# Layer-norm sums of x and x*x on GpSimd in float32, one float32 matmul placed after the first half of the keys

### What is the reference?

```python
x = x + attn(layernorm(x), Mq, Mk, Mv)          # 8 heads, softmax over axis=2 of (B, H, i, j)
x = x + ffn(layernorm(x), W, Wp, bp, sim, ...)  # base matmul + gated low-rank term

def layernorm(x, eps=1e-5):
    m = mean(x, -1); v = var(x, -1)
    return (x - m) / sqrt(v + eps)
```

### What was edited?

GpSimd squares x in float32 and adds up both x and the squares over the eight tiles, to one tile of 512 columns (`pc`: 256 of sums, 256 of sums of squares); `var2` is now the second half of `pc`. TensorE sums both over the partitions in one float32 matmul of 512 columns, which comes after the first half of the keys and not before it. In VectorE's order the softmax sums, the read of the first keys and the first scaled values come before the variance. ScalarE takes six exponentials, where it took four, before the second norm's activations.

```diff
-TURNS = ("ST", "K0", "K1", "Q0", ...
+TURNS = ("K0", "ST", "K1", "Q0", ...
...
-        xsq = S("xsq", [128, DT * 256], BF16)
+        xsq = S("xsq", [128, 1024], F32)
...
-        pc = S("pc", [128, 256], F32)
+        pc = S("pc", [128, 512], F32)
...
-        var2 = S("var2", [128, 256], F32)
+        var2 = pc[:, 256:512]
...
                 e.wait_ge(d_xo, 4 * b + 2)
+                if b == 0:
+                    e.wait_ge(d_pp, 8)
+                else:
+                    e.wait_ge(g_ln, n)
+                e.tensor_tensor(xsq[:], xx[:, 0:1024], xx[:, 0:1024], op=ALU.mult
+                                ).then_inc(g_ln, 1)
+                e.tensor_tensor(pa[:], xx[:, 0:512], xx[:, 512:1024], op=ALU.add
+                                ).then_inc(g_ln, 1)
+                e.wait_ge(g_ln, n + 2)
+                e.tensor_tensor(pb[:], xsq[:, 0:512], xsq[:, 512:1024], op=ALU.add
+                                ).then_inc(g_ln, 1)
+                e.wait_ge(d_xo, 4 * b + 4)
+                e.wait_ge(g_ln, n + 3)
+                e.tensor_tensor(xsq[:], xx[:, 1024:2048], xx[:, 1024:2048], op=ALU.mult
+                                ).then_inc(g_ln, 1)
+                e.tensor_tensor(pa[:], pa[:], xx[:, 1024:1536], op=ALU.add
+                                ).then_inc(g_ln, 1)
+                e.wait_ge(g_ln, n + 4)
+                e.tensor_tensor(pb[:], pb[:], xsq[:, 0:512], op=ALU.add
+                                ).then_inc(g_ln, 1)
+                e.wait_ge(g_ln, n + 5)
+                e.tensor_tensor(pa[:], pa[:], xx[:, 1536:2048], op=ALU.add
+                                ).then_inc(g_ln, 1)
+                e.wait_ge(g_ln, n + 6)
+                e.tensor_tensor(pb[:], pb[:], xsq[:, 512:1024], op=ALU.add
+                                ).then_inc(g_ln, 1)
+                e.wait_ge(g_ln, n + 7)
                 if b:
-                    e.wait_ge(p_st, b)
-                else:
-                    e.wait_ge(d_pp, 8)
-                e.tensor_tensor(xsq[:, 0:1024], xx[:, 0:1024], xx[:, 0:1024],
-                                op=ALU.mult).then_inc(g_ln, 1)
-                e.tensor_tensor(pa[:], xx[:, 0:512], xx[:, 512:1024],
-                                op=ALU.add).then_inc(g_ln, 1)
-                e.wait_ge(d_xo, 4 * b + 4)
-                e.tensor_tensor(xsq[:, 1024:2048], xx[:, 1024:2048], xx[:, 1024:2048],
-                                op=ALU.mult).then_inc(g_ln, 1)
-                e.tensor_tensor(pb[:], xx[:, 1024:1536], xx[:, 1536:2048],
-                                op=ALU.add).then_inc(g_ln, 1)
-                e.wait_ge(g_ln, n + 4)
-                e.tensor_tensor(pa[:], pa[:], pb[:], op=ALU.add).then_inc(g_ln, 1)
-                e.wait_ge(g_ln, n + 5)
-                e.tensor_tensor(pc[:], pa[:, 0:256], pa[:, 256:512], op=ALU.add
+                    e.wait_ge(a_r2, b)
+                e.tensor_tensor(pc[:, 0:256], pa[:, 0:256], pa[:, 256:512], op=ALU.add
+                                ).then_inc(g_ln, 1)
+                e.wait_ge(g_ln, n + 8)
+                e.tensor_tensor(pc[:, 256:512], pb[:, 0:256], pb[:, 256:512], op=ALU.add
                                 ).then_inc(g_ln, 1)
...
-                for d in range(DT):
-                    e.wait_ge(g_ln, 6 * b + (1 if d < 4 else 3))
-                    e.matmul(out[:, 256:512], onesb[:], xsq[:, d * 256:(d + 1) * 256],
-                             start=(d == 0), stop=(d == DT - 1))
-                e.wait_ge(g_ln, 6 * b + 6)
-                e.matmul(out[:, 0:256], ones32[:], pc[:], start=True, stop=True
+                e.wait_ge(g_ln, 10 * (b + 1))
+                e.matmul(out[:], ones32[:], pc[:], start=True, stop=True
                          ).then_inc(p_st, 1)
...
             def slot(t):                    # TensorE
                 scores(t, 0)
+                keys(t, 0)
                 statistics(t)
-                keys(t, 0)
                 scores(t, 1)
                 output(t, 0, 2)
...
             def slot(t):                    # VectorE
-                variance(t)
-                sums(t)
-                scale_values(t, 0)
-                keys(t, 0)
+                sums(t)
+                keys(t, 0)
+                scale_values(t, 0)
+                variance(t)
                 scale_values(t, 1)
...
-                exps(t, 0, 4)
+                exps(t, 0, 6)
                 second_norm(t)
-                exps(t, 4, 3)
+                exps(t, 6, 1)
```

More of the change, by code:

```diff
@@ L88, in unlay @@
     return yb.reshape(128, 8, 8, 256).transpose(1, 3, 2, 0).reshape(C, D)
-TURNS = ("ST", "K0", "K1", "Q0", "Q1", "U0", "U1", "U2", "U3", "V0", "V1", "P0", "P1",
+TURNS = ("K0", "ST", "K1", "Q0", "Q1", "U0", "U1", "U2", "U3", "V0", "V1", "P0", "P1",
          "V2", "V3", "R1", "R2", "G", "F0", "F1", "F2", "F3")
@@ L157, in build_program @@
         identb = S("identb", [128, 128], BF16)
-        onesb = S("onesb", [128, 128], BF16)
         ones32 = S("ones32", [128, 128], F32)
@@ L416, in gpsimd_prog @@
                 xx = x2[b % 2]
-                n = 6 * b
+                n = 10 * b
                 e.wait_ge(d_xo, 4 * b + 2)
-                if b:
-                    e.wait_ge(p_st, b)
-                else:
-                    e.wait_ge(d_pp, 8)
-                e.tensor_tensor(xsq[:, 0:1024], xx[:, 0:1024], xx[:, 0:1024],
-                                op=ALU.mult).then_inc(g_ln, 1)
-                e.tensor_tensor(pa[:], xx[:, 0:512], xx[:, 512:1024],
-                                op=ALU.add).then_inc(g_ln, 1)
@@ L683, in slot @@
                 ffn(t, 3)
-            e.wait_ge(d_c, 4)
+            e.wait_ge(d_c, 3)
             keys(-1, 0)
@@ L758, in vector_prog @@
             e.memset(ones32[:], 1.0 / 1024.0).then_inc(d_c, 1)
-            e.memset(onesb[:], 1.0 / 1024.0).then_inc(d_c, 1)
             e.memset(gd[:], 0.0).then_inc(d_c, 1)
@@ L812, in variance @@
                 e.wait_ge(d_m, b + 1)
-                e.tensor_tensor(var2[:], m2[:], m2[:], op=ALU.mult).then_inc(d_m2, 1)
+                e.tensor_tensor(var2, m2[:], m2[:], op=ALU.mult).then_inc(d_m2, 1)
                 e.wait_ge(d_m2, b + 1)
-                e.tensor_tensor(var2[:], src[:, 256:512], var2[:], op=ALU.subtract
+                e.tensor_tensor(var2, src[:, 256:512], var2, op=ALU.subtract
                                 ).then_inc(done(t, "ST"), 1)
@@ L898, in logits @@
                 if b == 0 and tt == 0:
-                    e.wait_ge(d_c, 5)
+                    e.wait_ge(d_c, 4)
                 e.tensor_copy(pl[:, tt, :], bank(t, f"P{tt}")[:, 256:PN]).then_inc(d_pl, 1)
@@ L1125, in second_norm @@
                 read_out(e, t, "ST")
-                e.activation(var2[:], var2[:], AF.Ln, bias=epsb[:], scale=1.0
+                e.activation(var2, var2, AF.Ln, bias=epsb[:], scale=1.0
                              ).then_inc(a_l2, 1)
                 e.wait_ge(a_l2, b + 1)
-                e.activation(rs2[:], var2[:], AF.Exp, bias=0.0, scale=-0.5
+                e.activation(rs2[:], var2, AF.Exp, bias=0.0, scale=-0.5
                              ).then_inc(a_r2, 1)
```

### What did one profiled run look like?

One profiled execution on the slowest core, in us unless ns is written; L12 is line 12 of the kernel. 1 busy time (PEld: TensorE's weight loads), 2 busy tenths in 40 slices (PEclk: granted clock), 3 DMA queues, 4 the chain that ended last, 5 costly groups with the idle time before them and its releaser, 6 DMA issues.

```text
span 900.7 us, 16754 instructions; the slowest of 8 cores (897.7 to 900.7 us)
## 1 busy us (share of the span) xinstructions
PE 813.2 (90%) x5193; PEld 441.1 (49%) x5256; DVE 406.1 (45%) x720; ACT 606.6 (67%) x1284; POOL 137.2 (15%) x108
## 2 busy tenths in 40 slices
PE   0489988999999999999999999999999999988886
PEld 0344634464555546464555546464555546443554
DVE  2222425445354645445354545445354544342534
ACT  0168577767777677877777677877777777778411
POOL 0010021121203021121203021121203011121230
PEclk9879898999999999999999999999999999999999
DMA  9996030130312322130322323130312313020202
GB/s 157 192 205 153 12 102 29 33 137 9 118 60 71 107 71 106 27 143 9 118 60 71 106 71 107 28 138 12 118 59 71 107 24 107 1 94 1 94 1 94
DMA packets 48995, 72.52 MB, mean 81 GB/s; under 512 B 36240, under 2 KB 37520, under 8 KB 44304
## 3 DMA queue, kind: packets, MB, share of 16 engines
q1 hardware_dynamic: 46864, 64.28, 23.9%
q0 software_dynamic: 2048, 7.17, 5.0%
HBM read 49.26 MB, written 16.78 MB: 73 GB/s over the span
## 4 chain that ended last, share of the span: by engine, by line
PE 86%; issue 4%; ACT 4%; DMA 3%; DVE 2%; POOL 0%; SPq 0%; ACTq 0%; DVEq 0%; POOLq 0%
PE ps_x L459 14%; PE ps_o L496 13%; PE ps_m L474 12%; PE ps_o L494 12%; PE ps_m L593 12%; PE ps_m L546 7%; PE ps_m L562 6%; PE ps_m L528 4%; ACT s_E L1116 3%; PE ps_m L508 2%; PE ps_m L598 1%; DMA s_ks<-s_kn 1%; PE ps_m L511 1%; DMA s_h1T<-s_h1tok 1%; DMA s_xtok<-xn 1%
## 5 line engine op out<-in xcount | busy, mean ns | idle before, releaser
L1116 ACT ACTIVATE s_E<-ps_x 128x1024 bf16<-128x1024 f32 x512 | 521.1, 1022 | 210.0 <-PE ps_x L461 209.8
L496 PE MATMUL ps_o<-s_E,s_vs 128*128 128x512 bf16 x512 | 195.8, 382 | 24.0 <-ACT s_E L1116 14.1
L494 PE MATMUL ps_o<-s_E,s_vs 128*128 128x512 bf16 x464 | 178.5, 385 | 0.0
L593 PE MATMUL ps_m<-s_h,s_wwt 128*128 128x256 bf16 x960 | 121.5, 273 | 0.0
L474 PE MATMUL ps_m<-s_wv,s_h1T 128*128 128x512 bf16 x497 | 118.1, 379 | 2.3 <-issue 2.2
L459 PE MATMUL ps_x<-s_qn,s_kn 64*128 64x512 bf16 x256 | 100.3, 392 | 13.5 <-DMA s_ks<-s_kn 9.4
L424 POOL TENSOR_TENSOR s_xsq<-s_x 128x1024 bf16<-128x1024 f32 x16 | 30.3, 1894 | 512.3 <-DVE s_x L888 512.3
L494 PEld LDWEIGHTS ps_o<-s_E,s_vs 128*128 128x128 bf16 x512 | 50.0, 98 | 115.2 <-issue 73.6
L459 PE MATMUL ps_x<-s_qn,s_ks 64*128 64x512 bf16 x256 | 98.0, 383 | 8.8 <-ACT s_E L1116 8.8
L593 PEld LDWEIGHTS ps_m<-s_h,s_wwt 128*128 128x128 bf16 x960 | 90.4, 98 | 25.6 <-issue 12.6
L1116 ACT ACTIVATION_READ_ACCUMULATOR s_E<-ps_x 128x1 f32 x512 | 102.4, 200 | 0.0
(11 more groups left out here) (112 smaller groups left out, 818.5 us busy)
## 6 DMA issues: line engine op xcount, KB each, us to landing
s_xtok<-xn SPq DMA_DIRECT2D x32, 512.0 KB, 5.0
s_x<-xt SPq DMA_DIRECT2D x16, 1024.0 KB, 5.1
y<-s_x SPq DMA_DIRECT2D x15, 1024.0 KB, 4.1
s_ks<-s_kn SPq DMA_DIRECT2D x32, 128.0 KB, 2.6
s_wv<-wv POOLq DMA_DIRECT2D x1, 2048.0 KB, 17.2
s_wwt<-wwt POOLq DMA_DIRECT2D x1, 2048.0 KB, 24.6
s_wk<-wk POOLq DMA_DIRECT2D x1, 1024.0 KB, 13.9
s_wq<-wq POOLq DMA_DIRECT2D x1, 1024.0 KB, 19.4
```

The costliest lines, as they stand in the source:

```text
L494: e.matmul(ps_o[:, 0:512], w, et[:, 0:512], start=(i % 16 == 0), stop=(i % 16 == 15))
L496: e.matmul(ps_o[:, 512:1024], w, et[:, 512:1024], start=(i % 16 == 0), stop=(i % 16 == 15)).then_inc(p_o, 1)
L593: e.matmul(out[:, o * 256:(o + 1) * 256], wwt[:, w0:w0 + 128], h2[:, d * 256:(d + 1) * 256], start=(d == 0), stop=False)
L1116: e.activation(etile(g), ps_x[g % 2][:], AF.Exp, bias=0.0, scale=SCALE, accum_out=spart[b % 2][:, i:i + 1]).then_inc(a_e, 1)
```

### What were the times without the change?

| what | before |
|---|---|
| time, median of 3 runs | 902.42 us (901.58 to 902.47) |
| the profiled execution's own time | 902.22 us |
| its span on the slowest core (core 0) | 900.7 us (all cores 897.7 to 900.7) |
| TensorE matmul busy | 813.2 us, 90% of the span |
| ScalarE busy | 606.6 us, 67% |
| VectorE busy | 406.1 us, 45% |
| GpSimd busy | 137.2 us, 15% |
| granted TensorE clock, mean | 0.977 |
| chain of work that ended last | TensorE 86%, issue 4%, ScalarE 4%, DMA 3%, VectorE 2% |

### What happened to the run time?

Faster: a run takes 1.3% less time than it did.

The change takes the time from 902.05 us to 890.89 us (medians; ratio 0.9873, 95% interval 0.9861 to 0.9885), 11.2 us less.

What follows compares the result with a forecast made beforehand. TensorE was taken to bound the slots (90% busy). 15 us gained in 14 slots, less 4 for the last block and slot 1, gave 11, kept as 10: 892.5 us, likely between 887.5 and 898.

Steps and rivals of the forecast that it cites:

- The profile's page puts the wait before the output to an exponential, but VectorE's scaled values end last.: Head of a slot: TensorE waits 1.14 us before the first output matmul, for VectorE's scaled values behind the variance.
- The output starts 1.1 us earlier.: Head of a slot: output starts near 399.2 instead of 400.28, 1.1 us less, 15 us in 14 slots.
- TensorE's own shorter work doesn't limit that.: Head of a slot: eight bf16 matmuls go (0.9 us), the float32 matmul doubles, scores end near 398.8, before output near 399.2.
- GpSimd's second half takes 8.4 us, and the slots don't see it.: Steady slots: GpSimd's second half grows from 5.4 to 8.4 us, ending at 395.0, ahead of the matmul at 397.2.
- The last block, whose sums TensorE waits for after the last slot, loses 3.4 us: After the last slot: 3.0 us more for GpSimd and 0.4 for the wider matmul go straight to the end.
- Slot 1, which has no statistics and gets the key cast ahead of its scaled values, loses 0.7 us.: Slot 1: the key cast ahead of its scaled values costs about 0.7 us.
- The way to the other side: GpSimd's float32 instructions half as long again: TensorE waits 2 us in each slot, about 920 us; slower overall had chance 0.10.

### Why was the prediction right, and which terms were off?

The forecast was 892.5 us, and 890.89 came. The main cause is the one it named: VectorE, at the head of a slot, worked out the second norm's variance, which waits for the statistics, before it scaled the values for TensorE's first output matmul, and TensorE stood still for 1.0 us in each of twelve slots. The kernel before, core 1: first and last step of the variance, then the scaled values, then the output that waits for them.

```profile
394.95 0.42 DVE L811 COPY s_m<-ps_m 128x256 f32<-128x256 f32 x1 [1.39 <-PE ps_m L511]
...
396.01 0.42 DVE L815 TENSOR_TENSOR s_var<-ps_m,s_var 128x256 f32<-128x256 f32 x1
...
397.12 0.69 DVE L799 TENSOR_TENSOR s_vs<-s_vr,s_srec 128x512 bf16<-128x512 bf16 x1 [0.24 <-DVE s_srec L771]
...
398.06 0.38 PE L494 MATMUL ps_o<-s_E,s_vs 128*128 128x512 bf16 x1 [0.93 <-DVE s_vs L799]
```

Moving the softmax sums and the first scaled values ahead of the variance, with nothing else touched, brought the kernel from 902.3 us, as timed beside it, to 889.7 us. The new sums on GpSimd with all orders as before took 904.1 us, and the new orders with the old sums 888.7 us. So the orders carry the gain, and the sums, which give the change its name, carry none of it: with either order they cost about 2 us. Point by point:

- *The profile's page puts the wait before the output to an exponential, but VectorE's scaled values end last.* Right. On another core, whose records of that matmul are there, the wait is put to the scaled values; and with VectorE's order alone changed it is gone, from 1.00 us to nothing.
- *The output starts 1.1 us earlier.* A little small: 5.36 us into the slot became 4.11, so 1.25 us, of which 0.69 are the wait (1.00 to 0.31) and 0.56 the statistics and first keys (3.28 to 2.72). The forecast put 0.47 us between the scaled values and the matmul, read from the second matmul, since the first had no record; it was 0.25.
- *TensorE's own shorter work doesn't limit that.* Right for the bound: after the change TensorE still waits 0.31 us. The wider float32 matmul, which the trace shows as two passes, has them 0.43 us apart, close to the 0.45 forecast; in the narrower one of before they are 0.29 apart, where the forecast had 0.24. The forecast did not draw what follows: 0.44 us more of statistics would cost only 0.13. With the old bf16 sums in the new order, the slot took 49.58 us in place of 49.44. The sums are worth 0.14 us a slot there, 2 us in 14 slots.
- *GpSimd's second half takes 8.4 us, and the slots don't see it.* Right: 8.2 us, ended 2.3 us ahead of the matmul. The Trainium skill, on the page "GPSIMD Engine Reference", section "Elementwise — side-by-side cycle accounting", has an add of 2048 float32 elements with two inputs at 4497 ns; a quarter of that, an estimate by that page, would be 1.12 us, and the trace has 1.27 us for 512.
- *The last block, whose sums TensorE waits for after the last slot, loses 3.4 us: 3.0 for GpSimd's longer sums, 0.4 for the wider matmul.* Both terms came, as 2.7 and 0.35, but a third was left out, the clock, and it was as large. On core 1 the stretch from the start of GpSimd's last pass to the end went from 30.6 to 36.7 us, 6.1 more (5.7 as a mean over the cores): 2.7 are GpSimd's own (5.4 to 8.1), 1.4 the matmul behind it (its end 0.82 us after GpSimd's before, 2.19 after), 2.0 what follows. Of the last two, 0.35 us is the wider matmul (0.67 to 1.02 us where the clock is full) and about 3 the clock: the same matmul took 2.04 us here, and the four groups of eight matmuls behind it 5.93 us against 3.82. TensorE idled 4.79 us there, and the granted clock, 1.00 until almost the end of the wait, fell to a mean of 0.57 in the next 8 us, most of them at 1.2 GHz. Windows of core 1 after (stretch, length, busy us and instructions of PE, PEld, DVE, ACT, POOL, granted clock, DMA share, GB/s):

```profile
853.00:860.00 7.00, 2.91 (x27) 2.36 (x25) 1.38 (x2) 0.00 (x0) 7.00 (x7) 1.00 0.01 2
860.00:868.00 8.00, 7.30 (x33) 4.67 (x34) 1.96 (x4) 0.93 (x2) 0.55 (x1) 0.57 0.00 0
```

  Before, the wait there was 1.40 us on that core, and the clock stayed full behind it (a line of the timeline, then a window as above):

```profile
873.52 0.67 PE L511 MATMUL ps_m<-s_pc,s_ones 128*128 128x256 f32 x2 [1.40 <-POOL s_pc L436]
```

```profile
874.00:880.00 6.00, 4.12 (x37) 3.43 (x35) 3.74 (x6) 0.93 (x2) 0.00 (x0) 1.00 0.05 19
```

  The Trainium skill, on the page "TensorE: Matmul & The Clock Gate", section "What's actually happening", says that the default state is throttled and that activity releases it; the trace agrees, with 1.00 before the wait and 0.57 behind it. In the three kernels with the longer sums (the whole change, the sums alone, the change with four exponentials) the clock fell within 0.8 us of this matmul's start on 23 of 24 cores, and 2.7 us ahead of it on the other; in the three with the old sums it did not fall within 6 us of it on any core. With the old sums in the new order the end took 30.4 us on core 1, as before the change.
- *Slot 1, which has no statistics and gets the key cast ahead of its scaled values, loses 0.7 us.* A little small: 1.1, from 45.5 to 46.6 us as means over the cores with the whole change; 45.7 with VectorE's order alone, where the key cast stays behind the scaled values.

The sum, as measured (means over the eight cores): slots 3 to 14 gave 15.7 us (609.3 to 593.6), slot 2 gave 0.7, and the stretch from the start of slot 15, the last with scores, to GpSimd's last pass 3.0 (68.5 to 65.5). The end took 5.7 back, slot 1 1.1, and what lies ahead of it 0.2, so the mean span fell by 12.4 us and that of the slowest core by 11.6. The forecast had not seen slot 15: before the change the output waited 2.1 to 2.4 us there, and the clock fell behind that wait on six of the eight cores; after it the output waits 0.2 us at most there, and the clock is 1.00 behind it. Nor did slot 2 have the wait of the twelve: on core 1 its keys took 2.7 us, at a lower clock, and the scaled values were ready. So the forecast came this close in part by luck: the gain (19.4 us, forecast 15 and cut by 1 for waits that were not named) and the loss (7.0 us, forecast 4) were both put too small, and the errors cancelled in part.

The way to the other side (GpSimd's float32 instructions half as long again, 920 us) did not come: the square took 1.89 us with a float32 result and 1.89 with a bf16 one.

### What carries over to other kernels?

Look at the order in which an engine off the critical path takes its work: an item that waits for a late result, placed ahead of one that is ready and wanted, stalls the bounding engine, and swapping two items can be the whole gain. Take a change of many parts apart before believing its headline: here the orders alone gain 13.6 us, and the sums, under either order, cost about 2. Work that hides in the steady slots is paid where the pipeline fills and drains, and there about twice if TensorE's clock falls behind the wait.

### What was not expected of the hardware?

A wait of 4.79 us ahead of a short stretch of matmuls cost more than itself, through the clock: eight matmuls of 256 columns that take 1.04 us at 2.4 GHz took 1.91 us right behind it. Of the 6.1 us lost after the last slot on core 1, about 3 are the slower clock. A wait of 1.40 us at the same place left the granted clock at 1.00.
